# Transformer layer with experts: the attention's last maxima row sent a step sooner, and more work laid across the two seams of the experts' program

## The diff under test

Five things are altered. In the last pair of heads the second half's maxima are sent after step 2's negation rather than in step 3. In the first group of experts the next group's inputs are transposed, and copied by VectorE, ahead of the hidden layer. The last group's down projection signals its two halves apart, which VectorE copies and GpSimd scatters apart. TensorE computes the projections of the first two tiles of the combine program at the end of the experts' program, and SyncE loads two quarters of the second batch's attention output there. In the combine program the first load of expert rows is cut in two, as is the last store.

```diff
@@ attention, ScalarE, step g of a pair
-                    if g == 3:
+                    if g == 3 and more:
                         max_rows(i, 1)
...
                     if g == 2:
                         negate(i, 1)
+                        if not more:
+                            max_rows(i, 1)
@@ experts, SyncE
             for k in range(4):
                 e.wait_ge(seam["o"][k], 16)
             for k in range(2):
+                e.wait_ge(seam["ol"], 2 * k + 2)
+                e.dma_start(stage[0][:, :].rearrange("p (r s) -> p r s", r=HP)[:, :, k * 2 * P:(k + 1) * 2 * P],
+                            scr["o"].rearrange("(b r) p s -> b p r s", r=HP)[1, :, :, k * 2 * P:(k + 1) * 2 * P]).then_inc(seam["o"][k], 16)
+            for k in range(2):
                 e.wait_ge(seam["x"][k], 16)
@@ experts, GpSimd, scatter
                 for c in range(GT):
+                    if g == GROUPS - 1 and c:
+                        e.wait_ge(s_oe, GROUPS + 1)
                     e.indirect_dma_start(out=scr["eo"], ...
@@ experts, VectorE
                 one = a.next(1)
+                if first:
+                    turned(one)
                 low1(one, 0)
                 for j in range(NQ):
                     hidden(a, j)
-                turned(one)
+                if not first:
+                    turned(one)
...
             for q in range(TB // 2):
                 low(q)
-            outputs(last)
+                if q == 2:
+                    e.wait_ge(s_o, GROUPS)
+                    wait(e, s_os[last.u], last.same(16 * GT))
+                    e.tensor_copy(out[last.u][:, 0, :], po[:, 0, 0:D]).then_inc(s_oe, 1)
+            e.wait_ge(s_o, GROUPS + 1)
+            e.tensor_copy(out[last.u][:, 1, :], po[:, 1, 0:D]).then_inc(s_oe, 1)
@@ experts, TensorE
+                    if halves and c == 0:
+                        mm.then_inc(s_o, 1)
                 mm.then_inc(s_o, 1)
             def body(a):
                 first = isinstance(a.base, int) and a.off == 0
+                if first:
+                    turn(e, a.next(1))
                 hidden(a, after if first else None)
-                turn(e, a.next(1))
+                if not first:
+                    turn(e, a.next(1))
...
-            down(last)
+            down(last, True)
+            e.wait_ge(s_silu, 2 * NQ * GROUPS)
+            e.wait_ge(s_wl, 1)
+            for t in range(READY):                      # READY = 2
+                if t % 2 == 0:
+                    e.wait_ge(seam["ol"], t + 2)
+                for r in range(HP):
+                    for os, ws in PASSES:
+                        e.matmul(seam["pj"][t][:, 0:D], seam["oT"][0][os][:, r, t * P:(t + 1) * P], wo[ws][:, r, :],
+                                 start=(os + ws + r == 0), stop=(os == 1 and r == HP - 1))
@@ combine, SyncE
-            load_eo(At(0, 0), 0)
+            for tiles, landed in ((slice(0, 2), s_first), (slice(2, 4), s_eo[0][0])):
+                e.dma_start(eo[0][:, tiles, :, :].rearrange("p t k d -> p t (k d)"),
+                            scr["eo"].rearrange("(b t p k) d -> b p t (k d)", t=TB, p=P, k=2)[0, :, tiles, :]).then_inc(landed, 16)
             load_eo(At(0, 0), 1)
-            for k in range(3):
-                next_o(At(0, 0), k)
-                if k < 2:
-                    load_x(At(0, 1), k)
-                    load_eo(At(0, 1), k)
+            next_o(At(0, 0), 2)
+            for k in range(2):
+                load_x(At(0, 1), k)
+                load_eo(At(0, 1), k)
...
-            batch(At(0, NBATCH - 1), False, False)
+            last = At(0, NBATCH - 1)
+            store(last, 0)
+            for t in (4, 6):
+                e.wait_ge(s_res, last.n(TB, t + 4))
+                e.dma_start(io["out"]...[:, t:t + 2, :], res[last.u][:, t:t + 2, :]).then_inc(s_st[last.u][1], 16)
@@ combine, VectorE, tile t
+                first = isinstance(a.base, int) and a.off == 0
+                if first and t == 0:
+                    e.wait_ge(s_first, 16)
+                elif t % CT == 0 or first and t == 2:
                     e.wait_ge(s_eo[u][t // CT], a.same(16, 16))
@@ combine, TensorE
+            e.sem_inc(s_pj, READY)
             for u in range(2):
-                for t in range(TB):
+                for t in range(0 if u else READY, TB):
                     tile(At(0, u), t, u == 0)
```

More of the change, by code:

```diff
@@ L47 @@
 SCALE = 1.0 / 8.0
+READY = 2
 BEFORE_W10 = 7936
@@ L1695, in low @@
                 e.wait_ge(seam["oh"], q + 1)
-                e.tensor_tensor(out=lo, in0=src, in1=hi.bitcast(F32), op=ALU.subtract)
+                e.tensor_tensor(out=lo, in0=src, in1=hi.bitcast(F32), op=ALU.subtract).then_inc(seam["ol"], 1)
             for q in range(TB // 2):
                 low(q)
-            outputs(last)
+                if q == 2:
[4 more added lines that the diff above has]
+            e.tensor_copy(out[last.u][:, 1, :], po[:, 1, 0:D]).then_inc(s_oe, 1)
             for q in range(TB // 2, TB):
@@ L1785, in hidden, with down @@
                         after()
-            def down(a):
+            def down(a, halves=False):
                 q = a.u
@@ L1880, in combine_phase @@
         ph = Phase(nc, ctx, "cb")
-        sb, ps, sem = ph.sb, ph.ps, ph.sem
+        sb, sem = ph.sb, ph.sem
         CT = TB // 2
@@ L1900, in combine_phase @@
         sb("rest_space", [P, 3, HP, CT * P])
-        pj = [ps(f"pj{t}", [P, HALF]) for t in range(TB)]
+        pj = seam["pj"]
         s_oh, s_ol = (sem(n) for n in ("oh", "ol"))
@@ L1906, in combine_phase @@
         s_eo = [[sem(f"eo{u}{k}") for k in range(2)] for u in range(2)]
+        s_first = sem("first")
         s_st = [[sem(f"st{u}{k}") for k in range(2)] for u in range(2)]
@@ L1978, in _ @@
             batch(At(0, NBATCH - 2), True, False)
-            batch(At(0, NBATCH - 1), False, False)
+            last = At(0, NBATCH - 1)
+            store(last, 0)
+            for t in (4, 6):
+                e.wait_ge(s_res, last.n(TB, t + 4))
+                e.dma_start(io["out"][last.n(), :, :].rearrange("(t p) d -> p t d", p=P)[:, t:t + 2, :], res[last.u][:, t:t + 2, :]).then_inc(s_st[last.u][1], 16)
             for u in range(2):
                 for k in range(2):
-                    e.wait_ge(s_st[u][k], 16 * (NBATCH // 2 + 1))
+                    e.wait_ge(s_st[u][k], 16 * (NBATCH // 2 + 1 + u * k))
         @blk.vector
@@ L2156, in build @@
                 "oh": late.enter_context(nc.semaphore("seam_oh")),
+                "ol": late.enter_context(nc.semaphore("seam_ol")),
             }
@@ L2165, in build @@
                 tiles.enter_context(nc.sbuf_tensor("seam_fit1", [P, BEFORE_W11 - BEFORE_W10 - HP * TB // 2 * P], F32))
+                seam["pj"] = [tiles.enter_context(nc.psum_tensor(f"seam_pj{t}", [P, HALF], F32)) for t in range(TB)]
                 seam["oT"] = [[over("oT00"), over("oT01")], [over("oT10"), first_weights]]
```

## What the kernel has to compute

```python
x = L0_attn_x                                  # (8, 1024, 256) float32
xn = _layernorm(x)
# attention on xn: layer norm with scale and bias, low-rank q/k/v (128), 16 heads of 64, rotary
scores = jnp.einsum('bhqd,bhkd->bhqk', q, k) * scale
attn = jax.nn.softmax(scores, axis=-1)
out = jnp.einsum('bhqk,bhkd->bhqd', attn, v)
s = out.transpose(0, 2, 1, 3).reshape(b, s, H * DH) @ w_out.T + residual
# experts on xn: 8 experts, 2 of them per token, each with a capacity
k_probs, k_idx = jax.lax.top_k(jax.nn.softmax(xf @ router_w.T), 2)
buf = jnp.zeros((E, capacity, H)).at[flat_e, slot].add(dispatched)
h = jax.nn.silu(jnp.einsum('ech,ehf->ecf', buf, w1))
out_buf = jnp.einsum('ecf,efh->ech', h, w2)
g = _silu(combined_with_k_probs + xn)
x = x + s * g
```

## Baseline

| | before |
|---|---|
| time, median of 3 (lowest to highest) | 3813.0 us (3809.55 to 3813.72) |
| profiled execution: time, span | 3812.24 us, 3810.7 us |
| granted TensorE clock, mean | 0.992 |
| busy over the span: PE, DVE, ACT, POOL | 98%, 89%, 74%, 23% |
| 3610 to 3620 us: PE busy, granted clock | 4.75 us, 0.50 |
| 3620 to 3630 us: PE, DVE busy, DMA rate | 10.00 us, 6.87 us, 373 GB/s |
| 3630 to 3640 us: PE, DVE busy, DMA rate | 10.00 us, 7.91 us, 359 GB/s |
| 3640 to 3650 us: PE, DVE busy, DMA rate | 10.00 us, 8.72 us, 366 GB/s |
| 3680 to 3720 us: PE, DVE busy, DMA rate | 40.00 us, 40.00 us, 372 GB/s |
| chain that ended last | PE L2095 from 3615.25 us for 51.31 us, then DVE to the end |

### Profiler output for the unedited kernel

How to read it: one execution, slowest core, us unless ns; L and a number is a source line. 1 busy time by engine, 2 the same in 40 slices (tenths; PEclk the granted TensorE clock), 3 DMA queues, 4 the chain that set the end, 5 groups by cost and what they waited for, 6 DMA issues and landing times. The chain is left out here.

```text
span 3810.7 us, 77724 instructions
## 1 busy us (share of the span) xinstructions
PE 3726.0 (98%) x24340; PEld 2374.1 (62%) x24340; DVE 3381.8 (89%) x4656; ACT 2812.0 (74%) x4075; POOL 859.1 (23%) x796
## 2 busy tenths in 40 slices
PE   7979999999999999999999999999999999999999
PEld 5744444444444444444444444444499999999999
DVE  8869999999999999999999999999777777777699
ACT  5757878787787878778877878787766666666555
POOL 2204544520000000000000000000166666666500
PEclk9989999999999999999999999999999999999999
DMA  7964555544344444444343444443366666666697
GB/s 267 355 242 129 174 159 159 163 136 138 116 138 124 137 126 131 132 122 138 115 139 118 137 126 137 126 133 107 114 210 217 218 216 218 219 217 219 216 368 271
DMA packets 397301, 659.74 MB, mean 173 GB/s; under 512 B 140142, under 2 KB 288751, under 8 KB 361137
## 3 DMA queue, kind: packets, MB, share of 16 engines
q1 hardware_dynamic: 349344, 447.75, 37.6%
q0 software_dynamic: 45200, 208.52, 15.7%
q10 hardware_dynamic: 2688, 2.63, 0.2%
HBM read 453.07 MB, written 138.81 MB: 155 GB/s over the span
## 5 line engine op out<-in xcount | busy, mean ns | idle before, releaser
L1123 ACT ACTIVATE at_ex<-at_st 128x1024 f32<-128x1024 f32 x1024 | 1047.1, 1023 | 120.3 <-PE at_st L1291 100.7
L1304 PE MATMUL at_pv<-at_ex,at_v 128*64 128x512 f32 x4096 | 994.1, 606 | 0.0
L1146 ACT ACTIVATE at_fr<-at_fr 128x512 f32<-128x512 f32 x1024 | 600.0, 586 | 345.5 <-PE at_fr L1314 293.1
L974 DVE TENSOR_REDUCE at_mx<-at_fr 128x1 f32<-128x512 f32 x1024 | 703.3, 687 | 130.0 <-PE at_fr L1311 75.2
L985 DVE TENSOR_TENSOR at_sum<-at_sum,at_ex 128x1024 f32<-128x1024 f32 x512 | 624.9, 1220 | 12.5 <-ACT at_ex L1123 1.4
L1589 POOL DMA_INDIRECT seam_stage<-in_w,keep_widx x142 | 139.1, 979 | 1942.1 <-DVE at_rotk L950 1866.7
L1304 PEld LDWEIGHTS at_pv<-at_ex,at_v 128*64 128x64 f32 x4096 | 249.1, 136 | 510.6 <-issue 495.3
L1314 PE MATMUL at_fr<-at_kfar,at_qh 64*128 64x512 f32 x1024 | 467.1, 456 | 19.0 <-DVE at_mx L974 11.0
L1311 PE MATMUL at_fr<-at_kdif,at_qh 64*128 64x512 f32 x1024 | 472.4, 461 | 2.7 <-DVE at_mx L974 2.4
L1311 PEld LDWEIGHTS at_fr<-at_kdif,at_qh 64*128 64x128 f32 x1024 | 188.4, 184 | 417.8 <-issue 410.8
L1781 PE MATMUL ex_h<-ex_xT,ex_w 128*128 128x256 f32 x3408 | 422.3, 284 | 4.2 <-issue 4.2
(11 more groups left out here) (183 smaller groups left out, 5638.6 us busy)
## 6 DMA issues: line engine op xcount, KB each, us to landing
at_cq<-scr_c SPq DMA_DIRECT2D x62, 1024.0 KB, 6.4
at_ck<-scr_c SPq DMA_DIRECT2D x62, 1024.0 KB
scr_v<-pj_v SPq DMA_DIRECT2D x64, 512.0 KB, 7.0
at_v<-scr_v SPq DMA_DIRECT2D x64, 512.0 KB, 7.0
mid_rec<-scr_rec SPq DMA_DIRECT2D x256, 128.0 KB
scr_o<-mid_oT SPq DMA_DIRECT2D x64, 512.0 KB, 4.1
at_swpq<-at_rawq SPq DMA_DIRECT2D x124, 256.0 KB, 6.2
at_swpk<-at_rawk SPq DMA_DIRECT2D x124, 256.0 KB, 6.5
```

The costliest lines, as they stand in the source:

```text
L974: e.reduce_max(mx[k // QB][:, h * QB + k % QB:h * QB + k % QB + 1], fr[h][:, :], AX.X).then_inc(s_tr[h], 1)
L1123: e.activation(ex[k][:, :, :], st[u % 2][:, :, :], ACT.Exp, scale=SCALE).then_inc(s_exp, 1)
L1146: e.activation(fr[h][:, :], fr[h][:, :], ACT.Relu).then_inc(s_pos[h], 1)
L1304: mm = e.matmul(pv[n][rows[h], :], v[i.u][:, kt, rows[h]], ex[kt][:, h, :], start=(kt == 0), stop=(kt == KT - 1))
```

## Expected

TensorE was taken to bound attention and experts, VectorE the combine program, with DMA close behind. Terms 2.5 + 3.5 + 7 + 0.7 sum to 13.7 us, so 3799.3 us; predicted 3799.5 us, range 3793 to 3806.

## Timing with the edit

The edit hardly moved the run time (-0.35%).

The changed kernel takes 3797.59 us (median of 7 runs, 3795.99 to 3799.85) against 3811.31 us of the kernel before in the same comparison (median of 7, 3808.06 to 3813.72). The ratio is 0.9965, with a 95% interval of 0.9954 to 0.9976: faster by 0.35%, 13.7 us by the medians and 9.1 to 17.5 us by the interval. The profiled execution took 3796.71 us, with a span of 3795.1 us against 3810.7 us before.

A forecast was written before the change was run, and what follows sets the result against it.

The forecast's parts named there:

- The sum: Whole kernel: 2.5 + 3.5 + 7 + 0.7 = 13.7 us saved, so 3799.3 us; chance of faster 0.84.
- Attention's maxima: Attention's last pair: maxima sent at once cut about 1.5 us of TensorE's 3.18 us wait; half rate may go; term 2.5 us.
- The experts' first groups: Experts' second group: transposing ahead lets 2.8 us of matmuls fit in TensorE's 4.15 us wait for inputs; term 3.5 us.
- The program's start: Into the combine program: last scatter issued 1.97 us sooner, TensorE's two tiles end near 3612.8 us, program starts 1.5 us sooner.
- the slowdown which the prediction feared: 3816 us if 2 MB loaded early delayed last scatter and first expert rows over 6 us, earlier joints giving nothing; slower 0.02.
- VectorE's first tile: Combine program: smaller first load of expert rows lets VectorE begin near 3618.1 us instead of 3620.92.
- The tenth tile: Combine program: tile 9 starts 8 us sooner, waits of 3.41 and 2.51 us vanishing; DMA holds that to about 7.
- The halved last store: End of the combine program: halving the last store saves 0.7 us.

## Looking back

### Why the prediction was right on the whole, and where it was wrong

**The main cause.** The gain comes mostly from the joint between the experts and the combine program: from the first matmul of the last down projection to VectorE's tenth tile it took 49.49 us before and 40.88 us after, 8.61 us of the 12.63 us that the touched stretches gave in the two traces. Two parts of the change act there: the two tiles of the projection that TensorE computes at the end of the experts' program, and the early rows, two quarters of the second batch's attention output that are loaded there. Neither acts alone. With the halved last scatter kept, the stretch took 46.60 us without the early rows and without the two tiles, 45.33 us with the early rows alone, 47.20 us with the two tiles alone, and 40.88 us with both. Two chains feed VectorE in the program's first 30 us: TensorE's tiles, the first of them at a granted clock of 0.50 after the gap, and the second batch's rows by DMA and ScalarE. While either stays late, VectorE waits for it: 8.3 us for TensorE with the rows early and no tiles ahead, 6.9 us for ScalarE (and ScalarE for the rows) with the tiles ahead and the rows late. Mending only one buys 1.27 us (the rows) or costs 0.60 us (the tiles); together they buy 5.72 us. The times agree: 0.998 of the kernel before without the early rows, 0.9977 without the tiles, 0.9979 without both, and 0.9965 with both. The rest of the 8.61 us, 2.89 us, was there without either, mostly because the last scatter is issued sooner: its issue ended 2.6 us sooner, and the program began 3.21 us behind that end, as before (3.20 us).

**The sum** was 13.7 us and the time 3799.5 us, with 3793 to 3806 us around it; measured were 13.7 us by the medians and 3797.59 us. That the two agree to the tenth is luck: the interval of the measured gain is 9.1 to 17.5 us, the kernel before measured 3813.0 us when the forecast was made and 3811.31 us in the comparison, and terms missed both ways.

**Attention's maxima, given 2.5 us: too much for the traced pair.** The last pair's row of maxima is sent right behind its negation, and the prediction took the 1.6 us by which it is issued sooner for 1.5 us off TensorE's wait. It was issued 1.57 us sooner against the exponential of the same pair's step 3, but the wait fell only from 3.18 to 2.88 us, and the stretch from that exponential to TensorE's first work in the experts' program only by 0.28 us. From issue to use passed 5.69 us before and 6.96 us after, so 1.27 of the 1.57 us went into a longer way. The step that failed is "sent sooner, so there sooner": the 2 KB were issued into DMA engines full of the experts' weights. Windows of the changed kernel (us, busy us of PE, PEld, DVE, ACT, POOL, granted clock, DMA share, GB/s):

```profile
2721.00:2723.00 2.00, 2.00 (x16) 0.89 (x14) 1.79 (x4) 1.72 (x2) 1.48 (x2) 1.00 1.00 332
2723.00:2725.00 2.00, 0.80 (x4) 0.00 (x0) 1.90 (x3) 1.17 (x2) 0.00 (x0) 1.00 0.92 388
2725.00:2727.00 2.00, 0.32 (x2) 0.32 (x4) 1.03 (x1) 0.00 (x0) 0.00 (x0) 0.72 1.01 401
```

The DMA share is 0.92 to 1.01 while TensorE waits. With the load of the second experts' group's weights held back, 5.22 us passed from issue to use and the wait was 1.14 us; in the five executions without that (the changed kernel and four variants) it was 6.30 to 7.26 us and 2.22 to 3.16 us. The Trainium skill, "DMA: Bandwidth & Descriptors", section "Issuing engines are not separate DMA queues", says that transfers started by different engines run on the same 16 DMA engines and interleave; the traces agree, as a 2 KB transfer of ScalarE came 1.74 us sooner behind its issue once GpSimd's loads were put off. How the engines pick among their queues isn't shown. The half clock after the wait, which the prediction left open, stayed in the changed kernel, but is no fixed price: in five executions with the same attention code (the changed kernel and four variants of its later parts) that stretch took 26.71, 25.44, 23.70, 25.82 and 24.88 us, against 26.99 us in the one trace before. So the step gave between 0.3 and 3.3 us, 1.7 us in the mean, by one trace of before.

**The experts' first groups, given 3.5 us: 3.85 us at the spot, 2.9 us to the last group.** With the second group's inputs transposed ahead, the wait of 4.15 us became 0.20 and 1.40 us, the latter for the second weight half, which the prediction had named as what TensorE meets next. The half clock went too: the second group's 48 matmuls took 7.48 us before and 6.23 us after. But from the first down projection to the last it took 0.91 us more, which nothing in the prediction foresaw. With the transposes alone put back, 2.73 us were lost from the first expert work to the last down projection.

The prediction added these two terms, and they aren't independent. In the variant without the two tiles computed ahead, whose code here is that of the changed kernel, TensorE reached the experts soonest (23.70 us) and then waited 1.93 us for the second weight half and fell to half clock (the 48 matmuls took 7.47 us). From the exponential of step 3 to the first down projection it was 46.45 us before, and 42.32, 41.07, 40.87 and 40.50 us in four executions with both edits: 4.1 to 6.0 us, 5.3 us in the mean, for the 6.0 us forecast.

**The program's start, given 1.5 us: 1.43 us, for another reason.** The prediction let TensorE's two tiles set the start of the combine program. They ended 1.06 us before the program's first matmul, and with no tiles the start came at nearly the same place (12.98 us after the last down projection's first matmul, against 12.84). The last scatter's issue, one scatter sooner now, ended 2.61 us sooner, but with the early rows on the DMA engines its end led to the program's start in 4.38 us instead of 3.20. That is a small piece of the slowdown which the prediction feared, a last scatter delayed by more than 6 us: with no tiles ahead in either, the early rows alone moved the start from 11.66 to 12.98 us, by 1.3 us. With the rows late and the tiles ahead it came at 12.23 us, 0.45 us behind the tiles' end; there alone do the tiles seem to set it.

**VectorE's first tile, put at 2.8 us sooner: 2.87 us, 1.43 us of it by the start and 1.44 us behind it.** The prediction gave the latter to the smaller first load of expert rows. But the smaller load isn't enough for it. Without the two tiles the first addition came 5.72 to 5.73 us after the program's first matmul, as before (5.67 us), now waiting for TensorE. In the trace before, the row put its whole wait of 5.45 us down to the expert rows; but TensorE's first tile, computed at half clock in that trace too, can hardly have been sooner. Once a wait has two causes, the row names only the later.

**The tenth tile, put at 8 us sooner and at 7 for the DMA engines' sake: 8.61 us, in other pieces.** Beside the first tile's 2.8 us the prediction named two waits that would vanish, of 3.41 and 2.51 us, for the second batch's rows. They are ScalarE's. VectorE's own waits behind them were 2.10 and 1.28 us in the trace before:

```profile
3623.43 0.42 DVE L2001 TENSOR_TENSOR cb_att<-cb_pj,cb_xn 128x256 f32<-128x256 f32 x1 [1.18 <-PE cb_pj L2095]
...
3635.15 1.06 ACT L2054 ACTIVATE seam_oT<-seam_stage 128x1024 fp32r<-128x1024 f32 x1 [3.41 <-DMA seam_stage<-scr_o]
3636.24 1.23 DVE L1989 TENSOR_TENSOR seam_oT<-seam_stage,seam_oT 128x1024 fp32r<-128x1024 f32 x1 [2.10 <-ACT seam_oT L2054]
...
3642.38 1.06 ACT L2054 ACTIVATE seam_oT<-seam_raw 128x1024 fp32r<-128x1024 f32 x1 [2.51 <-DMA seam_raw<-scr_o]
3643.47 1.23 DVE L1989 TENSOR_TENSOR seam_oT<-seam_raw,seam_oT 128x1024 fp32r<-128x1024 f32 x1 [1.28 <-ACT seam_oT L2054]
```

Counted from the last down projection's first matmul, VectorE's first tile came 2.87 us sooner, the third 5.04, the sixth 7.23 and the tenth 8.61 us. So the rows gave 3.6 us, and the tiles that stood ready gave 2.2 us, to which the prediction put no figure. The DMA engines held nothing back: VectorE was busy 20.00 of 20 us at 369 GB/s, and from the tenth tile on both kernels take the same, 156.80 and 156.82 us. The 1 us taken off for a saturated DMA was a guess.

**The halved last store, given 0.7 us: 0.82 us in the one pair of traces.** From VectorE's last operation to the end are 2.61 us instead of 3.43.

In all, the touched stretches gave 12.63 us in the traces, 1.1 us less than the sum; the two spans differ by 15.60 us because 2.97 us of it arose ahead of the touched stretches, where executions of the same code spread by up to 2.4 us.

### What to carry to other kernels

Where two chains feed one engine at a joint, take both away on paper before pricing either, and ask of the releaser that a row names how late the next one was: here the tiles computed ahead alone cost 0.60 us, the early rows alone gave 1.27 us, and both gave 5.72 us. A small transfer that was awaited came here hardly sooner for being sent sooner, with the bulk around it, so look at the DMA share at its issue. Then look at what the engine meets once it comes sooner: with a load held back, TensorE came to the experts 4.49 us sooner than in the changed kernel, its wait cut by 1.74 us and a full clock behind it, and 2.7 us of that was given back some 30 us later, at the load that had been held.

### What the runs showed of the hardware

Short idle times of 2 to 3 us before the same matmuls, attention's scores behind the awaited maxima, had different ends. After a wait of 2.58 us the granted clock stayed at 1.00; after 2.22 us in another execution it fell to 0.50 within three matmul pairs, as their spacing of 0.23 us became 0.43. Windows of the two around the wait (us, busy us of PE, PEld, DVE, ACT, POOL, granted clock, DMA share, GB/s), where a mean of 1.00 is full rate throughout:

```profile
2722.00:2736.00 14.00, 11.42 (x74) 5.32 (x72) 7.60 (x10) 9.26 (x11) 3.54 (x4) 1.00 0.71 251
```

```profile
2722.00:2736.00 14.00, 11.78 (x66) 5.28 (x66) 7.75 (x9) 8.57 (x10) 2.43 (x3) 0.88 0.62 241
```

So the length of the wait alone doesn't say whether TensorE falls from 2.4 to 1.2 GHz.

The down projections' 48 matmuls took 6.00 us in the changed kernel and in each variant that had the transposes ahead in the first group, and 5.99 us before and in the one variant that had them back. From the first down projection to the last this comes with the 0.91 us above (830.28 us in both kernels of the old order, 831.19 to 831.24 us in the kernels of the new). The instructions inside these groups are the same. The cause wasn't found.
